# The end of a cross-attention kernel taken tile by tile, with the last residuals as TensorE products

### Which function is being tuned?

```python
text_p  = x @ W_text + b_text              # x: 4 x 2048 x 512
audio_p = ctx @ W_audio + b_audio          # ctx: 4 x 77 x 384
Q = layer_norm(text_p, g1, beta1)
K = layer_norm(audio_p, g2, beta2)
alpha = softmax(Q @ K.T / sqrt(512))       # 77 keys
h = (alpha @ audio_p) @ W_out + b_out
out = layer_norm(h + x, g_out, beta_out)   # eps 1e-5, all in float32
```

### What was edited?

The program's end is written anew. In the last step, guard, root, logits, exponentials, rounding, transposes and their copy are done for each tile alone. For the last two steps the residual (mix times the inverse of the softmax's sum, plus x) is no operation of VectorE any more: ScalarE writes a diagonal matrix of the sums (into `bt_rows`, free by then), TensorE multiplies x by it in fp32 and adds the mix in the same bank. Thus the bank holds the residual times the sum, and the layer norm's mean and epsilon are scaled by the sum and its square (`sums_of`, `sum_guard`). Squares and gain read that bank. In the last projection, the transposes of the parts of step LAST-1 stand behind six of its twelve passes in place of three. The fillers `keep_busy` of the end are gone. The second tile of step LAST-2 gets gain and shift from VectorE, its first tile and step LAST-3 from GpSimd, and the order of the stores differs.

```diff
...
         LAST = STEPS - 1
-        GAIN_P, SHIFT_P, MIX_P = psT[:], B_BANK[0], A_BANK[1]
-        gain_p_ready, shift_p_ready, early_gain, gained_ready, out_tail = sem("gain_p_ready"), sem("shift_p_ready"), sem("early_gain"), sem("gained_ready"), sem("out_tail")
+        GAIN_P, SHIFT_P = psT[:], B_BANK[0]
+        SUM_P = {(LAST - 1, 0): psO[:], (LAST - 1, 1): A_BANK[0], (LAST, 0): A_BANK[1], (LAST, 1): B_BANK[1]}
+        gain_p_ready, shift_p_ready, gained_ready, out_tail = sem("gain_p_ready"), sem("shift_p_ready"), sem("gained_ready"), sem("out_tail")
+        weight_ready, sums_ready = sem("weight_ready"), sem("sums_ready")
+
+        def weight(j, t):
+            n = T * (j - LAST + 1) + t
+            return bt_rows[:, n * P:(n + 1) * P]
...
-            for q, t, done, count in ((LAST - 2, 0, out_ready, T * (LAST - 2) + 1), (LAST - 1, 0, out_tail, 1),
-                                      (LAST - 1, 1, out_tail, 2), (LAST, 0, out_tail, 3),
-                                      (LAST - 2, 1, out_ready, T * (LAST - 2) + 2), (LAST, 1, out_tail, 4)):
+            def store(j, t, done, count):
                 sp.wait_ge(done, count)
-                dst = out[q % B, bass.ds(q // B * ROWS, ROWS), :].rearrange("(p t) d -> p t d", t=T)[:, t, :]
-                sp.dma_start(dst, zs[:, q % B, t, :]).then_inc(out_stored[q % B], 16)
+                dst = out[j % B, bass.ds(j // B * ROWS, ROWS), :].rearrange("(p t) d -> p t d", t=T)
+                if t is None:
+                    sp.dma_start(dst, zs[:, j % B, :, :]).then_inc(out_stored[j % B], 16)
+                else:
+                    sp.dma_start(dst[:, t, :], zs[:, j % B, t, :]).then_inc(out_stored[j % B], 16)
+
+            store(LAST - 2, 1, out_tail, 1)
+            store(LAST - 1, 0, out_tail, 2)
+            store(LAST - 3, None, out_ready, T * (LAST - 3) + T)
+            store(LAST - 1, 1, out_tail, 3)
+            store(LAST, 0, out_tail, 4)
+            store(LAST, 1, out_tail, 5)
+            store(LAST - 2, 0, out_ready, T * (LAST - 2) + 1)
...
-            root(STEPS, (LAST + 2) % B, 0, 2 * T)
-            mean_shift(STEPS, LAST - 2)
             def late_gain(j, t):
                 pool.wait_ge(z_ready, T * j + t + 1)
                 nc.gpsimd.tensor_tensor(zs[:, j % B, t, :], zs[:, j % B, t, :], gain[:], ALU.mult).then_inc(zg_ready, 1)
             def late_shift(j, t):
-                pool.wait_ge(zg_ready, T * j + t)
+                pool.wait_ge(zg_ready, T * j + t + 1)
                 nc.gpsimd.tensor_tensor(zs[:, j % B, t, :], zs[:, j % B, t, :], shift[:], ALU.add).then_inc(out_ready, 1)
+            root(STEPS - 1, (LAST + 1) % B, 0, 2 * T)
+            mean_shift(STEPS - 1, LAST - 3)
+            late_gain(LAST - 4, 1)
+            late_shift(LAST - 4, 1)
+            root(STEPS, (LAST + 2) % B, 0, 1)
+            late_gain(LAST - 3, 0)
+            root(STEPS + 1, (LAST + 2) % B, 1, 2 * T - 1)
+            mean_shift(STEPS + 1, LAST - 2)
+            late_shift(LAST - 3, 0)
             late_gain(LAST - 3, 1)
+            root(STEPS + 2, (LAST - 1) % B, T, T)
             late_shift(LAST - 3, 1)
+            root(STEPS + 3, LAST % B, T, 1)
             late_gain(LAST - 2, 0)
+            root(STEPS + 4, LAST % B, T + 1, 1)
             late_shift(LAST - 2, 0)
-            root(STEPS + 1, (LAST - 1) % B, T, T)
-            late_gain(LAST - 2, 1)
-            root(STEPS + 2, LAST % B, T, T)
-            late_shift(LAST - 2, 1)
...
             END = STEPS // B
+
+            def sum_weight(j, t):
+                act.wait_ge(prob_ready, T * j + t + 1)
+                nc.scalar.activation(weight(j, t), ident[:], ACT.Copy, scale=prob_sum[:, j % B, t:t + 1]).then_inc(weight_ready, 1)
+
+            def last_exponential(t):
+                act.wait_ge(max_ready, LAST + t + 1)
+                act.wait_ge(prob_lo_ready, LAST + t)
+                act.wait_ge(stat_ready, STEPS + 1)
+                nc.scalar.activation(prob[:, t, :], logits[:, LAST % 2, t, :], ACT.Exp, bias=neg_max[:, LAST % B, t:t + 1],
+                                     accum_out=prob_sum[:, LAST % B, t:t + 1]).then_inc(prob_ready, 1)
+
+            def last_round(t):
+                act.wait_ge(prob_ready, T * LAST + t + 1)
+                act.wait_ge(probT_psum, LAST)
+                nc.scalar.activation(parts[:, t, S_B:S_B + S], prob[:, t, :], ACT.Copy).then_inc(prob_hi_ready, 1)
+
+            def last_parts_out(t):
+                act.wait_ge(probT_psum, LAST + t + 1)
+                act.wait_ge(mix_psum, T * (LAST - 1))
+                nc.scalar.activation(parts_t[:, LAST % 2, t, :, :].rearrange("p h r -> p (h r)"),
+                                     psE[:, 2 * t * P:2 * (t + 1) * P], ACT.Copy).then_inc(parts_t_ready, 1)
+
+            def sum_square(j, t):
+                act.wait_ge(mix_psum, T * j + t + 1)
+                act.wait_ge(sums_ready, 2 * (j - LAST + 1) + 1)
+                act.wait_ge(sq_ready, T * (j - 1) + t + 1)
+                nc.scalar.activation(waste_act[:, t, :], SUM_P[j, t], ACT.Square, bias=mean_sum[:, j - LAST + 1, t:t + 1],
+                                     accum_out=stat[:, j % B, T + t:T + t + 1]).then_inc(sq_ready, 1)
+
+            params(GAIN_P, gain, x_lo_ready, T * STEPS, gain_p_ready)
+            square(0, END, 0)
+            normalise(0, END, 0)
+            exponentials(0, END)
+            prob_round(0, END)
+            sum_weight(LAST - 1, 0)
+            normalise(0, END, 1)
+            parts_out(0, END)
+            sum_weight(LAST - 1, 1)
+            square(0, END, 1)
+            last_exponential(0)
+            last_round(0)
             params(SHIFT_P, shift, quad_ready, T * LAST + 1, shift_p_ready)
+            sum_weight(LAST, 0)
+            sum_square(LAST - 1, 0)
+            last_exponential(1)
+            last_round(1)
+            sum_square(LAST - 1, 1)
+            last_parts_out(0)
+            sum_weight(LAST, 1)
+            sum_square(LAST, 0)
+            last_parts_out(1)
             normalise(1, END, 0)
-            exponentials(1, END)
-            prob_round(1, END)
-            parts_out(1, END)
-            square(1, END, 0)
-            square(1, END, 1)
-            normalise(1, END, 1)
-            for t in range(T):
-                square(2, END, t)
+            sum_square(LAST, 1)
...
+
+            def gained_sum(j, t):
+                q = j % B
+                dve.wait_ge(sq_ready, T * j + t + 1)
+                dve.wait_ge(sums_ready, 2 * (j - LAST + 1) + 1)
+                dve.wait_ge(out_stored[q], 16 * (PER_BATCH - 1))
+                nc.vector.scalar_tensor_tensor(zs[:, q, t, :], SUM_P[j, t], mean_sum[:, j - LAST + 1, t:t + 1], gain[:],
                                                ALU.add, ALU.mult).then_inc(gained_ready, 1)
...
-            def late_guard(j, at, w, squares):
-                dve.wait_ge(sq_ready, squares)
-                nc.vector.scalar_tensor_tensor(stat_eps[:, j % B, at:at + w], stat[:, j % B, at:at + w], H * EPS, floor[:, 0:w],
+            def score_guard(at, w, quads):
+                q = (LAST + 2) % B
+                dve.wait_ge(quad_ready, quads)
+                if at + w > T:
+                    dve.wait_ge(sq_ready, T * (LAST - 1))
+                nc.vector.scalar_tensor_tensor(stat_eps[:, q, at:at + w], stat[:, q, at:at + w], H * EPS, floor[:, 0:w],
                                                ALU.add, ALU.max).then_inc(stat_ready, 1)
-            written_out(body)
-
-
-            END = STEPS // B
+            def sum_guard(j, t, w):
+                dve.wait_ge(sq_ready, T * j + t + w)
+                dve.wait_ge(sums_ready, 2 * (j - LAST + 1) + 2)
+                nc.vector.tensor_tensor(stat_eps[:, j % B, T + t:T + t + w], stat[:, j % B, T + t:T + t + w],
+                                        eps_sum[:, j - LAST + 1, t:t + w], ALU.add).then_inc(stat_ready, 1)
+
+            def sums_of(j):
+                q, n = j % B, j - LAST + 1
+                dve.wait_ge(prob_ready, T * j + T)
+                nc.vector.tensor_tensor(mean_sum[:, n, :], sc[:, q, :, S], prob_sum[:, q, :], ALU.mult).then_inc(sums_ready, 1)
+                nc.vector.scalar_tensor_tensor(eps_sum[:, n, :], prob_sum[:, q, :], H * EPS, prob_sum[:, q, :],
+                                               ALU.mult, ALU.mult).then_inc(sums_ready, 1)
+
+            def last_logits(t):
+                q, r = LAST % B, (LAST + 2) % B
+                dve.wait_ge(rstd_ready, STEPS + t)
+                dve.wait_ge(sc_ready, T * LAST + t + 1)
+                nc.vector.scalar_tensor_tensor(logits[:, LAST % 2, t, :], sc[:, q, t, 0:S], rstd[:, r, t:t + 1], score_d[:, q, :],
+                                               ALU.mult, ALU.add).then_inc(logits_ready, 1)
+                dve.wait_ge(logits_ready, T * LAST + t + 1)
```

(141 more changed lines are left out.)

### Where does the old version spend its time?

The page is one execution under the profiler, slowest core; times in us unless marked ns, Lnnn a source line. Parts: engine busy times, 40 slices in busy tenths (PEclk is TensorE's granted clock), DMA queues, the critical chain, the costliest instruction groups (busy, mean ns, idle before and its releaser), DMA issues.

```text
span 284.8 us, 6029 instructions
## 1 busy us (share of the span) xinstructions
PE 267.6 (94%) x1735; PEld 239.9 (84%) x1735; DVE 229.5 (81%) x696; ACT 200.7 (70%) x499; POOL 208.1 (73%) x226
## 2 busy tenths in 40 slices
PE   7699999999999999999999999999999999999840
PEld 7579758989999999999998999999999999999720
DVE  2299874578888888888888888888888888888775
ACT  3574272336788888888888778888888878877771
POOL 5076500011599999999999999999999998998793
PEclk9999999999999999999999999999999999999985
DMA  6818794412244444444444444444444444552124
GB/s 181 300 49 287 284 329 136 132 45 76 74 148 146 154 148 157 155 156 154 150 149 148 147 147 147 148 148 147 149 160 152 168 153 157 156 174 97 76 110 184
DMA packets 21055, 44.02 MB, mean 155 GB/s; under 512 B 2114, under 2 KB 4750, under 8 KB 21034
## 3 DMA queue, kind: packets, MB, share of 16 engines
q1 hardware_dynamic: 20410, 42.74, 44.0%
q10 hardware_dynamic: 624, 1.06, 1.3%
HBM read 21.19 MB, written 16.78 MB: 133 GB/s over the span
## 4 chain that ended last, share of the span: by engine, by line
PE 84%; DVE 4%; POOL 3%; DMA 3%; issue 2%; ACT 2%; SPq 0%; DVEq 0%; POOLq 0%
PE psY L1094 42%; PE psO L1107 10%; PE psT L1026 10%; PE psY L1084 7%; PE psE L1069 3%; DMA xs<-in_L_xattn_W_text_dram 3%; PE psE L1070 2%; PE psY L1001 2%; PE psY L1046 2%; POOL vT_lo L375 1%; DVE hid L821 1%; POOL wo_lo L379 1%; PE psE L1036 1%; DVE waste_dve L803 1%; PE psY L974 1%
## 5 line engine op out<-in xcount | busy, mean ns | idle before, releaser
L1094 PE MATMUL psY<-proj_hi,x_hi 128*128 128x464 f32 (+3 forms) x256 | 86.1, 336 | 0.0
L1094 PE MATMUL psY<-proj_hi,x_lo 128*128 128x464 f32 (+3 forms) x256 | 83.3, 325 | 0.0
L1094 PE MATMUL psY<-proj_lo,x_hi 128*128 128x464 f32 (+3 forms) x256 | 83.0, 324 | 0.0
L418 POOL TENSOR_TENSOR zs<-zs,shift 128x512 f32<-128x512 f32 x56 | 72.3, 1291 | 4.4
L412 POOL TENSOR_TENSOR zs<-zs,gain 128x512 f32<-128x512 f32 x56 | 72.6, 1297 | 1.0 <-ACT zs L585 1.0
L424 POOL TENSOR_TENSOR rstd<-stat_eps,neg_half 128x4 f32<-128x4 f32 x31 | 31.6, 1018 | 45.8 <-DVE stat_eps L813 45.8
L574 ACT ACTIVATE waste_act<-hid,sc 128x512 bf16<-128x512 f32 x64 | 45.9, 718 | 10.1 <-DVE hid L821 10.1
L1094 PEld LDWEIGHTS psY<-proj_hi,x_lo 128*128 128x128 f32 x256 | 48.4, 189 | 1.6
L585 ACT ACTIVATE zs<-hid,shift,rstd 128x512 f32<-128x512 f32 x60 | 48.3, 805 | 1.3 <-POOL shift L448 1.3
L1094 PEld LDWEIGHTS psY<-proj_lo,x_hi 128*128 128x128 f32 x256 | 48.5, 189 | 0.8
L1094 PEld LDWEIGHTS psY<-proj_hi,x_hi 128*128 128x128 f32 x256 | 48.4, 189 | 0.7
(11 more groups left out here) (211 smaller groups left out, 490.2 us busy)
## 6 DMA issues: line engine op xcount, KB each, us to landing
xs<-in_x_dram SPq DMA_DIRECT2D x64, 256.0 KB, 3.0
out_dram<-zs SPq DMA_DIRECT2D x29, 512.0 KB, 3.7
out_dram<-zs SPq DMA_DIRECT2D x6, 256.0 KB, 2.0
xs<-in_L_xattn_W_text_dram SPq DMA_DIRECT2D x4, 256.0 KB, 5.2
xs<-in_L_xattn_W_out_dram SPq DMA_DIRECT2D x2, 512.0 KB, 4.7
wa<-in_L_xattn_W_audio_dram SPq DMA_DIRECT2D x1, 768.0 KB, 9.2
proj_hi<-proj_hi SPq DMA_DIRECT2D x1, 768.0 KB, 6.1
proj_lo<-proj_lo SPq DMA_DIRECT2D x1, 768.0 KB, 5.2
```

The source lines that it names most:

```text
L418: nc.gpsimd.tensor_tensor(zs[:, q, t, :], zs[:, q, t, :], shift[:], ALU.add).then_inc(out_ready, 1)
L1094: last = nc.tensor.matmul(psY[:, t, to:to + n0], part[:, par, t, k * P:(k + 1) * P], w[:, q, at:at + n0], start=(n == 0), stop=(n == len(P ...
```

### What were the times without the change?

| | |
|---|---|
| time, median of 3 | 285.28 us (285.06 to 288.7) |
| profiled execution | 286.57 us, its span 284.8 us |
| busy: TensorE, VectorE | 94%, 81% |
| busy: ScalarE, GpSimd | 70%, 73% |
| TensorE busy from 262 to 269 us | 6.30 of 7.00 us |
| TensorE busy from 269 to 276 us | 4.40 of 7.00 us, granted clock 0.95 |
| TensorE busy from 276 to 285 us | 0.20 of 9.00 us, granted clock 0.50 |

### What was predicted before the run?

TensorE bounds the kernel until about 268.5 us, then a serial end: 275.1 + 0.8 + 1.3 + 0.6 + 1.3 = 279.1, plus 3.2 for stores = 282.3, or 2.5 us less. Forecast 282.8 us, range 280.8 to 284.8.

### What happened to the run time?

Faster: a run takes 1.1% less time than it did.

The changed kernel took 282.81 us, median of four runs (281.42 to 283.89), against 285.58 us for the kernel before beside it (285.06 to 288.7): a ratio of 0.9891, 95% interval 0.9842 to 0.994. The profiled execution took 282.12 us, its span was 280.4 us.

What follows compares the result with a forecast made beforehand.

Steps and rivals of the forecast that it cites:

- Later transposes: Last projection: transposes three passes later remove about 0.5 us of TensorE's 0.70 us wait, so it ends near 268.0 us.
- fp32 products: Last two steps: four VectorE residuals (0.75 us each) become TensorE products, about 0.95 us each, replacing idle time and fillers.
- The path through the copies: Serial end: single-tile copies of transposed parts near 273.2 and 274.8 us, then ScalarE's normalising, GpSimd's gain, root and shift.
- GpSimd last, and 3.2 us for the last stores: Program's end: GpSimd ends at 279.1 us, VectorE about 278.6; 3.2 us of last stores follow, giving 282.3.
- The way to the other side: Rival: ScalarE's and GpSimd's in-order queues delay single tiles, last store 0.5 us later, 285.8 us; no separate chance given.

### Why was the prediction right, and what it did not see?

The forecast of 282.8 us met the measured 282.81 us, and most of its terms were measured close to their size. That it was met to 0.01 us is luck. The changed kernel's runs lie between 281.42 and 283.89 us. The gain was 2.8 us where 2.5 was forecast, and the kernel before took 285.58 us beside it, 0.3 us more than the 285.28 us that the forecast started from. What it did not name is the main cause: VectorE's queue.

Ends are counted here from VectorE's last subtraction for `x_lo`, which lies ahead of all that was changed, to the end of the profiled span: 24.65 us before, 21.84 us after.

- **Main cause.** From the end of the last projection to its own last instruction VectorE needed 13.16 us before and 10.93 us after: 2.23 of the 2.81 us by which the end is shorter. Of these, 1.68 us are idle time that is gone (2.48 to 0.80 us) and 0.55 us are less work (10.68 to 10.13 us). The four residuals that went to TensorE made room for a tile's gain and shift that GpSimd had done (0.74 us each), and the tile-by-tile softmax closed waits. Four operations that nothing waits for, put on VectorE in the changed kernel, raised its busy time there by 3.41 us and made the end 3.09 us longer, so its work counts nearly one for one. With the residuals put back, at an equally busy TensorE, the end was 1.74 us longer; with tile 0 of the last step waiting for tile 1 and fillers (products whose results nobody reads) in the wait, also 1.74 us; with both, 3.59 us. With the one tile's gain and shift back on GpSimd it was 2.18 us longer. These are prices within the new order and together more than the whole gain, not shares of it; what each of these parts would bring alone in the old order was not run. The new order without the residual products and the tile-by-tile softmax was 1.2 us slower than the old order with the later transposes and fillers.
- **Later transposes, forecast 0.5 us.** The projection ended 0.52 us earlier, and with the transposes put back in the changed kernel the end was 0.44 us longer. Alone in the old order they brought nothing (24.74 us of end against 24.65), because TensorE's granted clock fell to the lower level, 1.2 GHz, ahead of the last transposes, behind a wait of 1.54 us (1.53 us in the kernel before, where it fell only after them); with the wait filled they brought 0.41 us. The forecast did not see that this term needs the clock that the rest of the change keeps up.
- **fp32 products, forecast 0.95 us each.** They took 1.02 to 1.04 us. The forecast counted them in the place of idle time and fillers. The granted clock was 0.99 over the ten microseconds behind the projection, with no filler left. That the products alone keep it up is not shown: with all of them there and tile 0 waiting for tile 1, one took 1.91 us behind a wait of 2.09 us.
- **The path through the copies.** The forecast put ScalarE's copies of the single tiles' transposed parts at 273.2 and 274.8 us, GpSimd's end at 279.1 and VectorE's at 278.6. Moved to the time of the run before (1.59 us later) they were at 272.6, 274.5, 279.2 and 278.9. The points were close; the chain that ties them was not. It went from the second copy to ScalarE's normalising and GpSimd's gain, root and shift without a wait. In the trace normalising started 0.3 us earlier than forecast (at 274.8, not 275.1 us), and the root waited 0.45 us for the very last guard in VectorE's queue. With tile 0's copy earlier, TensorE ended 0.64 us sooner and the end came 0.17 us later.
- **GpSimd last, and 3.2 us for the last stores.** GpSimd did end last, 0.32 us behind VectorE, but that it set the end of the changed kernel is not shown. With the very last guard earlier, GpSimd ended 0.33 us ahead of VectorE, and in both kernels the end came 3.13 us behind VectorE's last instruction. The two are that close: with one more tile's gain and shift GpSimd did set the end, 2.18 us later. The forecast had read 3.2 us from VectorE's end in the kernel before and added them to GpSimd's end; from there it was 2.81 us, 0.4 us in the change's favour that the forecast did not have.
- **The way to the other side.** In-order queues that hold single tiles up were the rival, with 285.8 us. In the changed kernel ScalarE's queue did hold tile 0's copy (its transposes were done at 269.2 us, the copy began at 271.05), but moving it up did not shorten the end. How far they can go was seen elsewhere: with the residuals put back in a careless order ScalarE and TensorE stood still behind them, and the end was 26.66 us, 2.0 us longer than before any change.

What stays open: how much the split of the small operations (guards, roots, logits) costs by itself, and whether the end is shorter still with the small sums read from PSUM, so that GpSimd cannot hold them; neither was tried.

### What carries over to other kernels?

When a serial end is shortened, ask which engine is full afterwards: here the end was a chain of waits before and VectorE's and GpSimd's sums of work after, and then moving up a link of the old chain, the copy, gained nothing. Products that move an addition into TensorE's accumulation take work from the full engine, here 1.74 us of the end for four residuals, and they stand where TensorE would have waited or run fillers. Compare tails from a common event ahead of the change: the first 50 us differed by 1.5 us between two profiled runs of the same code, more than half of what the change brings.

### What did the runs show of the hardware?

**VectorE held until GpSimd ends.** In the changed kernel a product of 128x2 elements took 0.47 us where its like took 0.16, and a sum of 128x1 0.38 us where its like took 0.15, both with all inputs in SBUF:

```profile
269.97 1.28 POOL L466 TENSOR_TENSOR zs<-zs,gain 128x512 f32<-128x512 f32 x1
...
270.80 0.47 DVE L980 TENSOR_TENSOR mean_sum<-sc,prob_sum 128x2 f32<-128x2 f32 x1
...
272.16 1.27 POOL L470 TENSOR_TENSOR zs<-zs,shift 128x512 f32<-128x512 f32 x1
...
273.07 0.38 DVE L974 TENSOR_TENSOR stat_eps<-stat,eps_sum 128x1 f32<-128x1 f32 x1
```

The first ended at 271.27 us, GpSimd's gain at 271.25; the second at 273.45, the shift at 273.43. The large operations that ran beside GpSimd with one input in PSUM (the bank of the residual, or the copy of gain or shift) kept 0.74 to 0.75 us. The Trainium skill, SBUF — State Buffer, in the section on who interferes with whom, says that a VectorE instruction with two SBUF inputs contends with a GpSimd instruction that reads SBUF. These rows agree.

GpSimd was held too. With the four operations more on VectorE, one of which had begun 0.30 us earlier with both inputs in SBUF, a gain of GpSimd took 1.73 us where its like took 1.28:

```profile
268.85 0.91 DVE L979 SCALAR_TENSOR_TENSOR wa<-xs,sums 128x512 f32<-128x512 f32 x1
...
269.15 1.73 POOL L466 TENSOR_TENSOR zs<-zs,gain 128x512 f32<-128x512 f32 x1
```

**The start differs from run to run.** The first projection began between 48.48 and 52.22 us in the fourteen traces of this study, in which the code ahead of it does the same. In the three with the latest starts (51.91, 52.11 and 52.22 us) the granted clock was 0.83 from 10 to 20 us, and 1.00 in the others.
